# o2's high half by a scalar-tensor-tensor step in place of a copy

**Profiler page.** One profiled execution on the slowest core, in us unless ns is written; L12 is line 12 of the kernel. 1 busy time (PEld: TensorE's weight loads), 2 busy tenths in 40 slices (PEclk: granted clock), 3 DMA queues, 4 the chain that ended last, 5 costly groups with the idle time before them and its releaser, 6 DMA issues.

```text
span 56.8 us, 1154 instructions; the slowest of 8 cores (55.7 to 56.8 us)
## 1 busy us (share of the span) xinstructions
PE 51.6 (91%) x395; PEld 47.3 (83%) x395; DVE 41.4 (73%) x130; ACT 33.9 (60%) x71; POOL 29.7 (52%) x34
## 2 busy tenths in 40 slices
PE   1999499999999999999999999999999999999800
PEld 0342487999899999999999999999999999989600
DVE  2028959999573904996985999999989999348620
ACT  4403344369297996927849979979979670234000
POOL 4003700622999689898999696699540000005300
PEclk9999999999999999999999999999999999999996
DMA  0589799995000000000000000000000000000892
GB/s 0 205 241 148 279 277 323 309 309 219 6 0 12 6 0 0 0 0 0 0 0 0 17 0 0 0 0 0 0 0 0 0 0 0 12 0 0 317 359 64
DMA packets 3029, 4.40 MB, mean 77 GB/s; under 512 B 336, under 2 KB 1488, under 8 KB 3024
## 3 DMA queue, kind: packets, MB, share of 16 engines
q1 hardware_dynamic: 3024, 4.33, 24.6%
HBM read 3.28 MB, written 1.05 MB: 76 GB/s over the span
## 4 chain that ended last, share of the span: by engine, by line
PE 79%; DMA 10%; SPq 3%; DVE 2%; issue 1%; DVEq 0%
PE psum L608 66%; DMA w_raw<-in_w 10%; PE psum L697 6%; PE psum L648 3%; PE psum L731 3%; SPq L232 1%; DVE x_pair L571 1%; DVE w_hi L435 1%; SPq L238 1%; SPq L235 1%; PE psum L775 0%; PE psum L769 0%; DVEq L570 0%
## 5 line engine op out<-in xcount | busy, mean ns | idle before, releaser
L299 POOL TENSOR_TENSOR rstd<-mv,minus_half 128x2 f32<-128x2 f32 x8 | 7.2, 901 | 8.0 <-DVE mv L460 8.0
L451 DVE BATCH_NORM_STATS2 stats<-x_pair 128x6 f32<-128x256 f32 x16 | 6.0, 417 | 2.8 <-DMA x_pair<-in_x 2.6
L337 ACT ACTIVATE h<-x_pair,shift,rstd 128x256 f32<-128x256 f32 x12 | 6.6, 596 | 1.8 <-DVE shift L467 1.8
L324 POOL TENSOR_TENSOR x_pair<-x_pair,agg 128x512 f32<-128x512 f32 x1 | 1.3, 1292 | 9.8 <-ACT agg L415 9.8
L319 POOL TENSOR_TENSOR feat_lo<-feat,feat_hi 128x512 fp32r<-128x512 f32 x4 | 5.4, 1353 | 1.1 <-DVE feat_hi L517 1.1
L620 PE MATMUL psum<-zeros 128*128 128x512 bf16 x12 | 4.4, 540 | 1.2 <-DVE zeros L427 1.2
L608 PE MATMUL psum<-w_hi,feat_lo 128*128 128x256 f32 x32 | 5.4, 292 | 0.0
L608 PE MATMUL psum<-w_hi,feat_hi 128*128 128x256 f32 x32 | 5.3, 288 | 0.0
L309 POOL TENSOR_TENSOR x_pair<-x_pair,b_all 128x512 f32<-128x512 f32 x4 | 5.2, 1295 | 0.0
L608 PE MATMUL psum<-w_lo,feat_hi 128*128 128x256 f32 x32 | 5.1, 282 | 0.0
L366 ACT ACTIVATE feat<-psum,first 128x256 f32<-128x256 f32 x8 | 3.4, 476 | 2.9 <-PE psum L608 2.9
(11 more groups left out here) (98 smaller groups left out, 150.4 us busy)
## 6 DMA issues: line engine op xcount, KB each, us to landing
x_pair<-in_x SPq DMA_DIRECT2D x4, 256.0 KB, 4.6
w_raw<-in_w SPq DMA_DIRECT2D x3, 256.0 KB, 5.8
qk<-in_qkT SPq DMA_DIRECT2D x2, 256.0 KB, 7.1
out<-x_pair SPq DMA_DIRECT2D x4, 128.0 KB, 2.2
out<-x_pair SPq DMA_DIRECT2D x2, 256.0 KB, 2.5
aT<-in_adjT SPq DMA_DIRECT2D x3, 128.0 KB, 6.0
wv_raw<-in_wv SPq DMA_DIRECT2D x1, 256.0 KB, 6.7
first<-in_first SPq DMA_DIRECT2D x1, 134.0 KB, 3.9
```

Of the source, the lines that this page charges most:

```text
L299: pool.tensor_tensor(rstd[p][:], mv[p][:, :, 1], minus_half[:], ALU.pow).then_inc(rstd_made[layer], 1)
L337: nc.scalar.activation(dst[p][:, g], x_pair[p][:, g], ACT.Relu, bias=shift[p][:, g:g + 1], scale=rstd[p][:, g:g + 1]).then_inc(made, 1)
L451: last = nc.vector.bn_stats(stats[p][:, g, 0:6], x_pair[p][:, g, :])
```

**Timings so far.**

| what | value |
|---|---|
| time, median of 3 runs | 58.81 us (58.64 to 58.88) |
| profiled execution, its own time | 58.55 us |
| profiled execution, span of its slowest core | 56.8 us (the cores: 55.7 to 56.8) |
| TensorE matmul busy | 51.6 us, 91% |
| VectorE busy | 41.4 us, 73% |
| ScalarE busy | 33.9 us, 60% |
| GpSimd busy | 29.7 us, 52% |
| granted TensorE clock, this core | 0.99 of full speed |

**Task.**

```python
h = jnp.maximum(_layernorm(x, axis=-1), 0.0)
# three layers: adj @ (h @ W) + b, the first two followed by relu
x = x + _L0_gnn_ref(h, adj, W1, b1, W2, b2, W3, b3)
h = jnp.maximum(_layernorm(x, axis=-1), 0.0)
# q, k = split(h @ Wqk); w = scale * mask * sum(q * (adj @ (k * mask))); softmax(w) * (h @ Wv)
x = x + _L1_gnn_ref(h, adj, nodemask, Wqk, Wv)
```

**Modification.** The conversion of `feat` into `feat_hi` for o2 is written as a scalar-tensor-tensor operation, max(feat * 1, feat), with both tensor inputs the same tile and the scalar a column of ones. The column is a new tile of 128x1, written once by VectorE at the start; the first of the four steps waits on the semaphore of a later memset of the same engine. No step is moved to another engine or to another place in the order. BY_CHUNK["o2"] is empty, so all four pairs take the changed branch.

```diff
+        ones = sb("ones", [P, 1])
...
             nc.vector.memset(zeros[:], 0.0).then_inc(zeros_made, 1)
+            nc.vector.memset(ones[:], 1.0)
...
             def o2_high(p):
+                if on_dve["o2_hi", p] == 1:
+                    dve.wait_ge(eps_made, 1)
                 if p in BY_CHUNK["o2"]:
...
                 else:
                     dve.wait_ge(o2_made, C * on_act["o2", p])
-                    nc.vector.tensor_copy(feat_hi[p][:], feat[p][:]).then_inc(o2_hi_made[p], C)
+                    nc.vector.scalar_tensor_tensor(out=feat_hi[p][:], in0=feat[p][:], scalar=ones[:, 0:1], in1=feat[p][:],
+                                                   op0=ALU.mult, op1=ALU.max).then_inc(o2_hi_made[p], C)
```

**After the run.** The edit cost 1.6% of the run time.

The changed kernel takes 59.75 us (median of 4 runs, 59.24 to 59.90), the kernel before 58.80 us in the runs beside it (58.64 to 58.88). The ratio is 1.0158, 95% interval 1.0098 to 1.0218, which is 0.6 to 1.3 us more. The profiled execution has a span of 57.9 us on its slowest core, core 7. Several kernels here, the one before included, have now and then an execution over 1.5% longer than their fastest one, and the medians and ratios of all kernels leave these out.

What follows compares the result with a forecast made beforehand. TensorE was taken to set the pace from 17 to 45 us. Pair 0's 0.32 us plus about 0.15 for pair 1 gave 0.47 us on 58.81, so 59.3 us, range 58.8 to 59.9.

Steps and rivals of the forecast that it cites:

- The length of the step: VectorE's o2 high-half step, made four times: about 0.74 us against the copy's 0.41, about 0.32 us longer each.
- The first pair has no slack: Pair 0: TensorE's matmuls start right after GpSimd's low half, so the whole 0.32 us should reach TensorE.
- The second pair: Pair 1: copy has slack, but a longer step may hold GpSimd's qk subtraction another 0 to 0.3 us; about 0.15 summed.
- Nothing from the fourth and third pair: Pairs 3 and 2: their o2 steps have more room, so no added time is expected.
- TensorE gives nothing back later: TensorE after the delays: no idle time later in which to give the loss back.
- The way to the other side: Plain-rate step lets GpSimd run beside it; GpSimd ends 0.2 us earlier around pairs 1 and 3; 58.8 us; within 0.5%: 0.25.

**Why the time went up, and where the prediction was right and wrong.**

The main cause: a step with two SBUF sources takes 0.74 us where the copy took 0.41, and it stands at two places where GpSimd, and behind it TensorE, has no slack. Each of these places passes the whole 0.33 us on. With the step at the first pair alone the kernel took 59.04 us, at the second pair alone 59.08 us, at the last two alone 58.92 us, at all four 59.75 us, against 58.5 to 58.9 us with copies; the stretch from about 20 to 50 us grew by 0.3, 0.3, 0.1 and 0.76 us.

**The length of the step (0.74 us, so 0.32 us more): right.** It took 0.74 us at three of four places. A plain maximum of the tile with itself took 0.68 us and a multiplication by the column, with one source, 0.47 us, so 0.27 us are due to the second source and 0.06 us to the column with its multiplication. The fixed part of about 0.2 us, taken off twice the time of a half as long step, holds too: twice 0.475 less 0.74 us is 0.21 us. The Trainium skill, "VectorE: DVE Perf Modes", section "Mode 2×_2P — use both read ports for one tensor", says that a copy or a tensor-scalar operation between SBUF tiles may use both read ports for its single tensor and make two results per cycle, even in fp32, and that a two-tensor operation cannot, since its second tensor holds the second port. The trace agrees: at the 0.96 GHz that the Trainium skill states on the same page, section "Specifications", the difference for 512 elements is estimated at 0.27 us, and 0.68 less 0.41 us is measured.

**The first pair has no slack, all of 0.32 us arrives: right.** From the block of 8 matmuls ahead of it to the pass that reads the low half it was 1.90 to 1.99 us before and 2.23 to 2.29 us after.

**The second pair (0 to 0.3 us, put into the sum as 0.15): the mechanism was right, the term was mis-sized.** It measured 0.34 us. GpSimd's subtraction of qk, which stands ahead of the second pair's low half in GpSimd's list, starts 0.09 us behind VectorE's step and is held up by it. It took 1.48, 1.54, 1.74 and 1.80 us with steps of 0.42, 0.48, 0.68 and 0.74 us: all that the step is longer, it is longer. The rows before had shown that this queue ended just ahead of TensorE's reading (27.42 and 27.47 us), so halving the term had no ground. The Trainium skill, "SBUF — State Buffer", section "Who interferes with whom", says that the two engines share a pair of ports under an exclusive lock: a VectorE instruction with two SBUF inputs contends with a GpSimd instruction that reads SBUF, so does one in a mode that uses both ports, and there the later one fully blocks. These runs agree in the growth: copy and two-source step alike held GpSimd back, one for one with their length. They do not show a block of the whole overlap: a GpSimd subtraction of this size takes 1.28 to 1.30 us undisturbed, and it lost about 0.20 of 0.33 us of overlap behind the copy and 0.51 of 0.65 us behind the long step. With the low half put ahead of that subtraction the wait at the second pair was gone, the stretch from 20 to 50 us was 0.3 us shorter than in the changed kernel (29.7 against 30.0 us), and the mean span of the cores 0.25 us shorter. The time of the slowest core, 59.55 us against 59.75 us, scattered too much to show it.

**Nothing from the fourth and third pair: wrong by a little.** With the step at these two alone the stretch grew by 0.12 us, all of it ahead of the third pair's step. The low halves of these pairs had their slack, but the step of the fourth pair also stands ahead of another product's low half in VectorE's own list, and I had looked only at the readers of o2.

**TensorE gives nothing back later: right.** The part from the last of these places to the softmax's transpose took 17.05 us before and after on all cores, within 0.01 us, and the tail behind it 7.7 to 8.1 us of span before and 7.8 to 8.0 us after.

**The way to the other side (the plain rate lets GpSimd run beside it): did not come.** Two sources hold GpSimd back as the copy does, only longer: its subtraction took 1.80 us, not less than the 1.49 us of before.

**The sum.** 0.47 us was forecast, which made 59.3 us; 0.76 us was measured in the stretch, and 0.95 us in the median time. 59.75 us lies in the range of 58.8 to 59.9 us, near its end. Of the missing 0.48 us some 0.19 us belong to the halved term of the second pair and 0.12 us to the fourth pair. The last 0.2 us arise outside the stretch, and no term of the sum stood for them. All kernels with the column show such a rest: over the eight cores the mean span grew by 0.1 to 0.2 us more than the stretch, also with one source and the column (58.77 us, mean span 0.24 us more, stretch 0.1 us more). Its cause stays open, and part of it may be scatter. In the profiled executions the last cores reached the matmuls ahead of the first pair's product at 19.66 us before (core 7) and at 20.03 and 20.04 us after (cores 7 and 3). On core 7 the first weight was there later by as much: its rounding began at 8.41 us before and at 8.77 us after. One profiled execution of each kernel cannot tell this from scatter, and no kernel was run without the column and with the rest of the change.

**What to carry to other kernels.**

The price of a VectorE operation on SBUF tiles is set first by how many tensors it reads: in this kernel one source of 128x512 took 0.41 to 0.48 us and two took 0.68 to 0.74 us. Look for it on GpSimd as well: in this kernel one that started 0.09 us behind the step grew by all that the step grew (0.42 to 0.74 us, against 1.48 to 1.80 us), and neither the waits nor the chain name VectorE for it. Ask of each lengthened step not who reads its result, but what stands behind it in its own list and in the list of the engine it blocks, and give a queue that ends within 0.05 us of its reader no discount.

**What the runs showed that I had not expected.**

A [P, 1] column as scalar, with the multiplication by it, costs about 0.06 us for each instruction: 0.47 against 0.41 us with one source, 0.74 against 0.68 us with two. No run takes the column and the multiplication apart. The blocking goes both ways. A copy of 128x512 takes 0.42 us where nothing is in its way, but the untouched one of o1 of pair 2 took 0.98 us before and 1.32 us after: it starts 0.25 us behind a GpSimd subtraction (1.29 us from 27.32 us on) and ends 0.28 us behind its end. And the loads scatter more than the whole effect: in the profiled execution with the low half first, the matmuls ahead of the first pair's product started anywhere from 18.5 to 21.0 us, core by core, while the stretch from them to the softmax's transpose repeated within 0.1 us. For a change of half a microsecond that stretch, read on eight cores, says more than a few medians, and the mean span of the cores says more than the slowest one.
